# Cross-attention ramp: the first pair's query products from x before its normalisation

### What does this kernel compute?

```python
mu = jnp.mean(input, axis=(1, 2), keepdims=True)      # one mean and variance for each sample
var = jnp.var(input, axis=(1, 2), keepdims=True)
xn = (input - mu) * jax.lax.rsqrt(var + EPS)
xn = xn * gamma[None, :, None] + beta[None, :, None]
q = jnp.einsum('oc,ncs->nos', Wq, xn) + bq[None, :, None]
kv = jnp.einsum('od,nds->nos', Wkv, context) + bkv[None, :, None]
...
att = jax.nn.softmax(jnp.einsum('nhqc,nhkc->nhqk', q * scale, k * scale), axis=-1)
y = jnp.einsum('nhqk,nhkc->nhqc', att, v)
...
out = jnp.einsum('co,nos->ncs', Wo, y) + bo[None, :, None]
return input + out
```

### What was edited?

The four query products of the first pair are made of x times gamma, before its statistics are known. The inverse deviation of each sample enters as the scale, and the mean, beta and bq enter as a bias, when a product is moved out of PSUM. The four products stand in the ramp, in banks of their own; qq 2 and qq 3 ride no more, and z 4 moves from ride 9 to ride 6. The second pair's statistics are taken inside the first units, and POOL normalises its x after unit 5. The fold weights are one transfer, the first sample's context and the first pair's x go first, and the averaging matrix is written on the chip instead of being loaded. Of the 18 fillers ahead of the products 7 stay.

```diff
-FIELDS0 = [("block", P), ("gamma", 1), ("beta", 1), ("wq", HP * CC), ("wk", HP * CC), ("bq", 2 * HP),
+FIELDS0 = [("gamma", 1), ("beta", 1), ("bq", 2 * HP), ("wq", HP * CC), ("wk", HP * CC),
...
-PARTS0 = [0, OFF0["wq"][0], OFF0["wv"][0], WIDTH0]
+PARTS0 = [0, OFF0["wv"][0], WIDTH0]
...
+    block_mean = banks[0][:, 0:1]
+    sample_var = banks[0][:, 2:4]
+    sample_mean = banks[1][:, P:P + 2]
+    early_fold = banks[1][:, P + 2:P + 2 + 3 * HP].rearrange("p (v k) -> p v k", k=3)
+    block_mean1, block_var1 = banks[7][:, 0:1], banks[7][:, 1:2]
+    qk_fold0 = [b[:, 0:CC] for b in (banks[1], banks[4])]
+    qk_fold = [b[:, 0:HP * CC].rearrange("p (v c) -> p v c", v=HP) for b in unit_banks[1]]
...
-    RIDES = {0: ("qq", 2), 1: ("qq", 3), 2: ("z", 0), 3: ("z", 1), 4: ("z", 2), 5: ("z", 3), 6: ("qq", 4), 7: ("qq", 5),
-             8: ("qq", 6), 9: ("z", 4), 10: ("qq", 7), 11: ("z", 5), 12: ("z", 6), 13: ("z", 7)}
+    RIDES = {2: ("z", 0), 3: ("z", 1), 4: ("z", 2), 5: ("z", 3), 6: ("z", 4), 7: ("qq", 4),
+             8: ("qq", 5), 9: ("qq", 6), 10: ("qq", 7), 11: ("z", 5), 12: ("z", 6), 13: ("z", 7)}
...
+    def early(s, v):
+
+        return banks[((7, 5), (2, 3), (4, 6), (7, 5))[v][s]][:, 0:C]
+
+    EARLY_BY_DVE = [(1, 0), (1, 1), (1, 3)]
+    EARLY_BY_ACT = [(0, 0), (0, 1), (0, 2), (1, 2), (0, 3)]
+
+    def early_taken(s, v):
+
+        return (EARLY_BY_DVE if (s, v) in EARLY_BY_DVE else EARLY_BY_ACT).index((s, v)) + 1
...
-        sp.dma_start(X[:, :, :], dram["x_dram"].rearrange("(a s) l n -> (s l) a n", s=2)).then_inc(loaded_x, 16)
+        x = dram["x_dram"].rearrange("(a s) l n -> (s l) a n", s=2)
+        context = dram["ctx_dram"].rearrange("b l n -> l b n")
+        sp.dma_start(X[:, 0, :], x[:, 0, :]).then_inc(loaded_x[0], 16)
         for half in range(2):
-            sp.dma_start(cd[HALF[half], :, :], dram["ctx_dram"].rearrange("b l n -> l b n"))\
-                .then_inc(loaded_cd[half], 16)
-        last = slice(*PARTS0[2:4])
-        sp.dma_start(p0[:, last], dram["params0_dram"][:, last]).then_inc(loaded0[2], 16)
-        for loaded in (loaded0[1], *loaded_cd, loaded0[2]):
+            sp.dma_start(cd[HALF[half], 0, :], context[:, 0, :]).then_inc(loaded_cd[0][half], 16)
+        for half in range(2):
+            sp.dma_start(cd[HALF[half], 1:B, :], context[:, 1:B, :]).then_inc(loaded_cd[1][half], 16)
+        sp.dma_start(X[:, 1, :], x[:, 1, :]).then_inc(loaded_x[1], 16)
+        for loaded in (*loaded0, *loaded_cd[1], loaded_x[1]):
             sp.wait_ge(loaded, 16)
         sp.dma_start(shared.shift[:, :, :, :], dram["shift_dram"]).then_inc(loaded_shift, 16)
         sp.dma_start(shared.state[:, :, :, :], dram["state_dram"]).then_inc(loaded_state, 16)
         sp.dma_start(shared.params[:, :], dram["params_dram"]).then_inc(loaded_params, 16)
...
-        pool.wait_ge(loaded0[2], 16)
+        pool.wait_ge(loaded0[0], 16)
+        pool.wait_ge(loaded_x[0], 16)
+        nc.gpsimd.tensor_scalar(xg[:, :], X[:, 0, :], par0("gamma"), 1.0, ALU.mult, ALU.mult).then_inc(xg_ready, 1)
+        pool.wait_ge(loaded0[1], 16)
         nc.gpsimd.tensor_copy(ident[:, :], par0("ident")).then_inc(ident_copied, 1)
+
+        def normalise_x1():
+
+            pool.wait_ge(gn_rstd, 2)
+            nc.gpsimd.tensor_scalar(gn_scale[:, 1:2], rstd1[:, :], par0("gamma"), 1.0, ALU.mult, ALU.mult)\
+                .then_inc(gn_affine, 1)
+            pool.wait_ge(gn_affine, 1)
+            pool.wait_ge(mean_kept, 1)
+            nc.gpsimd.tensor_tensor(shift_neg[:, :], mean1[:, :], gn_scale[:, 1:2], ALU.mult).then_inc(gn_affine, 1)
+            pool.wait_ge(gn_affine, 2)
+            nc.gpsimd.tensor_scalar(gn_shift[:, 1:2], shift_neg[:, :], -1.0, par0("beta"), ALU.mult, ALU.add)\
+                .then_inc(gn_affine, 1)
+            pool.wait_ge(gn_affine, 3)
+            nc.gpsimd.tensor_scalar(xn[:, 1, :], X[:, 1, :], gn_scale[:, 1:2], gn_shift[:, 1:2],
+                                    ALU.mult, ALU.add).then_inc(xn_ready, 1)
...
+            if g == 5:
+                normalise_x1()
...
-        dve.wait_ge(loaded_x, 16)
-        for p in range(PAIRS):
-            nc.vector.bn_stats(stats[:, p, :], X[:, p, :]).then_inc(stats_done, 1)
-        for p in range(PAIRS):
-            dve.wait_ge(stats_done, p + 1)
-            nc.vector.bn_aggr(moments[:, p, :], stats[:, p, :]).then_inc(stats_done, 1)
-        mean, var = moments[:, :, 0], moments[:, :, 1]
-        dve.wait_ge(stats_done, 2 * PAIRS)
+        nc.vector.memset(own[:, :, :], 0.0).then_inc(own_set, 1)
+        nc.vector.memset(block[:, :], 0.0).then_inc(blocks_set, 1)
+        dve.wait_ge(blocks_set, 1)
...
+        dve.wait_ge(loaded_x[0], 16)
+        nc.vector.bn_stats(stats[:, 0, :], X[:, 0, :]).then_inc(stats_done, 1)
+        dve.wait_ge(stats_done, 1)
+        nc.vector.bn_aggr(moments[:, 0, :], stats[:, 0, :]).then_inc(stats_done, 1)
         dve.wait_ge(gn_means, 1)
-        nc.vector.tensor_tensor(offset[:, :], mean, block_mean, ALU.subtract).then_inc(gn_offsets, 1)
+        nc.vector.tensor_tensor(offset[:, 0:1], moments[:, 0, 0:1], block_mean, ALU.subtract).then_inc(gn_offsets, 1)
...
-        nc.vector.tensor_tensor(spread[:, :], spread[:, :], var, ALU.add).then_inc(gn_offsets, 1)
+        dve.wait_ge(own_set, 1)
+        for s, rows in enumerate(HALF):
+            nc.vector.scalar_tensor_tensor(own[rows, 0, s:s + 1], offset[rows, 0:1], offset[rows, 0:1],
+                                           moments[rows, 0, 1:2], ALU.mult, ALU.add).then_inc(gn_offsets, 1)
         dve.wait_ge(qk_folded, 1)
-        nc.vector.tensor_scalar(wqk[:, :, 1, :], qk_fold[1], SCALE, None, ALU.mult).then_inc(wqk_by_dve, 1)
-        dve.wait_ge(gn_rstd, 1)
-        nc.vector.tensor_scalar(gn_scale[:, :], rstd[:, :], par0("gamma"), None, ALU.mult).then_inc(gn_affine, 1)
-        dve.wait_ge(gn_affine, 1)
-        nc.vector.tensor_tensor(shift_neg[:, :], gn_scale[:, :], block_mean, ALU.mult).then_inc(gn_affine, 1)
-        dve.wait_ge(gn_affine, 2)
-        nc.vector.tensor_scalar(gn_shift[:, :], shift_neg[:, :], -1.0, par0("beta"), ALU.mult, ALU.add)\
-            .then_inc(gn_affine, 1)
-        dve.wait_ge(gn_affine, 3)
-        for p in range(PAIRS):
-            nc.vector.tensor_scalar(xn[:, p, :], X[:, p, :], gn_scale[:, p:p + 1], gn_shift[:, p:p + 1],
-                                    ALU.mult, ALU.add).then_inc(xn_ready, 1)
-        dve.wait_ge(bias_folded, 1)
-        for h in range(2):
-            nc.vector.tensor_scalar(qq_bias[HALF[h], :], bias_fold[HALF[h], :, h], SCALE, None, ALU.mult)\
-                .then_inc(qq_bias_ready, 1)
-        dve.wait_ge(qq_bias_ready, 2)
+        nc.vector.tensor_scalar(wqk[:, 1:HP, 1, :], qk_fold[1][:, 1:HP, :], SCALE, None, ALU.mult)\
+            .then_inc(wqk_by_dve, 1)
+
...
+            dve.wait_ge(early_folded, group)
+            cols = slice(2 + 3 * first if first else 0, 2 + 3 * last)
+            nc.vector.tensor_copy(early_kept[:, cols], banks[1][:, P:P + 2 + 3 * HP][:, cols]).then_inc(bias_folded, 1)
+            dve.wait_ge(bias_folded, group)
+            nc.vector.scalar_tensor_tensor(early_const[:, heads], kept[:, heads, 2], SCALE, kept[:, heads, 1],
+                                           ALU.mult, ALU.add).then_inc(early_bias_ready, 1)
+            nc.vector.scalar_tensor_tensor(early_shift[:, heads, :], means, -1.0, gammas, ALU.mult, ALU.mult)\
+                .then_inc(early_bias_ready, 1)
+            dve.wait_ge(early_bias_ready, done + 2)
+            dve.wait_ge(gn_rstd, 1)
+            nc.vector.tensor_tensor(early_bias[:, heads, :], early_shift[:, heads, :], by_sample, ALU.mult)\
+                .then_inc(early_bias_ready, 1)
+            dve.wait_ge(early_bias_ready, done + 3)
+            nc.vector.tensor_tensor(early_bias[:, heads, :], early_bias[:, heads, :], consts, ALU.add)\
+                .then_inc(early_first, 1)
 
...
+            dve.wait_ge(qq_full, v + 1)
+            dve.wait_ge(early_first, 2 if v else 1)
+            nc.vector.tensor_scalar(qq[:, s, v, :], early(s, v), rstd[:, s:s + 1], early_bias[:, v, s:s + 1],
...
+        def moments1():
...
+            dve.wait_ge(loaded_x[1], 16)
+            nc.vector.bn_stats(stats[:, 1, :], X[:, 1, :]).then_inc(stats_done, 1)
+            dve.wait_ge(stats_done, 3)
+            nc.vector.bn_aggr(moments[:, 1, :], stats[:, 1, :]).then_inc(stats_done, 1)
+
+        def spread_of_1():
+
+            dve.wait_ge(gn_means, 2)
+            nc.vector.tensor_tensor(offset[:, 1:2], moments[:, 1, 0:1], block_mean1, ALU.subtract)\
+                .then_inc(gn_offsets, 1)
+            dve.wait_ge(gn_offsets, 4)
+            nc.vector.scalar_tensor_tensor(spread1[:, :], offset[:, 1:2], offset[:, 1:2], moments[:, 1, 1:2],
+                                           ALU.mult, ALU.add).then_inc(gn_offsets, 1)
+            nc.vector.tensor_tensor(mean1[:, :], moments[:, 1, 0:1], offset[:, 1:2], ALU.subtract)\
...
-        take_qq(0)
```

(207 more changed lines are left out.)

52 lines of the change are left out of this document (18 added, 34 removed).

### Where does the old version spend its time?

How to read it: one execution, slowest core, us unless ns; L and a number is a source line. 1 busy time by engine, 2 the same in 40 slices (tenths; PEclk the granted TensorE clock), 3 DMA queues, 4 the chain that set the end, 5 groups by cost and what they waited for, 6 DMA issues and landing times.

```text
span 119.1 us, 2574 instructions; the slowest of 8 cores (115.6 to 119.1 us)
## 1 busy us (share of the span) xinstructions
PE 103.3 (87%) x924; PEld 70.2 (59%) x924; DVE 86.4 (73%) x207; ACT 64.6 (54%) x206; POOL 48.3 (41%) x94
## 2 busy tenths in 40 slices
PE   6999979999999999998886988999998397884990
PEld 2355867767747575766544545676867344451880
DVE  0346889787988979697954445975999997368852
ACT  4022688979697959797693071027254005604830
POOL 0000175747375685757474000151988682000000
PEclk9999999999999999999997699999999959999999
DMA  1990999960000000000000000000000000000002
GB/s 49 233 190 24 171 303 298 345 241 0 0 6 0 0 3 6 0 0 6 3 0 0 6 0 0 0 0 0 3 0 0 0 6 0 0 0 0 0 0 88
DMA packets 1980, 5.89 MB, mean 49 GB/s; under 512 B 432, under 2 KB 1584, under 8 KB 1840
## 3 DMA queue, kind: packets, MB, share of 16 engines
q1 hardware_dynamic: 1680, 5.40, 16.1%
q10 hardware_dynamic: 288, 0.33, 1.4%
HBM read 5.47 MB, written 0.26 MB: 48 GB/s over the span
## 4 chain that ended last, share of the span: by engine, by line
PE 51%; DVE 18%; ACT 9%; issue 8%; POOL 6%; DMA 5%; ACTq 0%; DVEq 0%
PE bank L777 13%; PE bank L760 6%; PE bank L1270 5%; POOL probs L400 5%; DMA params_sb<-params_dram 5%; ACT probs L591 4%; PE bank L731 4%; DVE neg_max L466 3%; PE bank L246 3%; PE bank L148 3%; PE bank L1362 2%; DVE xj L1007 2%; DVE pT L497 2%; PE bank L1442 2%; PE bank L707 2%
## 5 line engine op out<-in xcount | busy, mean ns | idle before, releaser
L400 POOL TENSOR_SCALAR probs<-probs,recip 128x256 f32<-128x256 f32 x64 | 29.6, 478 | 21.5 <-DVE recip L472 21.3
L591 ACT ACTIVATE probs<-bank,neg_max 128x256 f32<-128x256 f32 x64 | 29.8, 495 | 4.0 <-DVE neg_max L466 4.0
L731 PE MATMUL bank<-cd,qq 64*128 64x256 f32 x128 | 23.4, 384 | 0.3 <-ACT qq L599 0.2
L466 DVE TENSOR_REDUCE neg_max<-bank 128x2 f32<-128x512 f32 x32 | 21.0, 679 | 2.1 <-PE bank L731 1.2
L777 PE MATMUL bank<-pT,z 128*64 128x256 f32 x128 | 17.7, 415 | 0.4 <-ACT pT L617 0.3
L731 PEld LDWEIGHTS bank<-cd,qq 64*128 64x128 f32 x128 | 16.4, 187 | 1.5 <-ACT qq L599 0.6
L760 PE MATMUL bank<-ident,probs 64*128 64x64 f32 x256 | 13.0, 229 | 4.3 <-POOL probs L400 4.2
L497 DVE COPY pT<-bank 128x512 f32<-128x512 f32 x16 | 11.0, 687 | 7.2 <-PE bank L760 7.0
L760 PEld LDWEIGHTS bank<-ident,probs 64*128 64x128 f32 x256 | 10.7, 138 | 9.0 <-POOL probs L400 4.8
L591 ACT ACTIVATION_READ_ACCUMULATOR probs<-bank,neg_max 128x1 f32 x64 | 14.4, 226 | 0.0
L777 PEld LDWEIGHTS bank<-pT,z 128*64 128x64 f32 x128 | 8.7, 144 | 7.6 <-issue 3.1
(11 more groups left out here) (143 smaller groups left out, 162.1 us busy)
## 6 DMA issues: line engine op xcount, KB each, us to landing
params_sb<-params_dram SPq DMA_DIRECT2D x1, 3888.0 KB, 16.4
cd<-ctx_dram SPq DMA_DIRECT2D x2, 256.0 KB, 7.3
params_sb<-params_dram SPq DMA_DIRECT2D x1, 322.5 KB, 7.6
params_sb<-params_dram ACTq DMA_DIRECT2D x1, 260.0 KB, 5.6
X<-x_dram SPq DMA_DIRECT2D x1, 256.0 KB, 3.6
out_dram<-X SPq DMA_DIRECT2D x2, 128.0 KB, 1.7
params_sb<-params_dram ACTq DMA_DIRECT2D x1, 65.0 KB, 3.4
state_sb<-state_dram SPq DMA_DIRECT2D x1, 32.0 KB, 3.1
```

Of the source, the lines that this page charges most:

```text
L400: nc.gpsimd.tensor_scalar(row, row, recip[:, s, n:n + 1], 1.0, ALU.mult, ALU.mult)\
L466: nc.vector.tensor_reduce(neg_max[:, s, 2 * h:2 * h + 2], shape3(scores(g, h)), mybir.AxisListType.X, ALU.max, negate=True).then_inc(max_r ...
L591: nc.scalar.activation(probs[:, s, h, q, :], scores(g, h)[:, q * C:(q + 1) * C], ACT.Exp, bias=neg_max[:, s, n:n + 1], accum_out=sums[:, s ...
L731: ins = nc.tensor.matmul(scores(g, h)[:, q * C:(q + 1) * C], qq[HALF[h], m, v, q * P:(q + 1) * P], cd[HALF[h], m, :], start=True, stop=True)
```

### How fast was the old version?

| | before |
|---|---|
| time, median | 121.51 us |
| the profiled execution's own time | 120.89 us |
| its span, slowest core | 119.1 us |
| spans of the 8 cores | 115.6 to 119.1 us |
| PE busy | 103.3 us (87%) |
| DVE busy | 86.4 us (73%) |
| ACT busy | 64.6 us (54%) |
| POOL busy | 48.3 us (41%) |

### What was expected?

The prediction took the ramp's chain of waits up to the first score as the bound: about 0.9 us ahead near 17 us, less 0.4 for POOL and small matmuls, 0.5 us net, giving 121.0 us, range 119.6 to 122.3.

### Faster or slower?

New time over old: 1.043, so slower.

The changed kernel takes 126.94 us against 121.51 us before: the ratio is 1.043, with a 95% interval from 1.038 to 1.048. It is slower by 5.4 us. The ratio leaves out executions in which one half of the chip ran slower, so it isn't quite the quotient of the two medians. Its profiled execution has a span of 124.3 us on the slowest core, again core 5 (119.1 us before), and 120.8 to 124.3 us over the cores.

What follows compares the result with a forecast made beforehand.

Steps and rivals of the forecast that it cites:

- Weights early: Start of the ramp: fold weights, sent first and competing with only a 128 KB half of X, land near 5.3 us, not 6.8.
- The first score at about 10.3 us, 0.8 earlier: End of the ramp: from weights at 5.3 us through folds, statistics and biases, the first score comes at about 10.3 us.
- The sum: Ramp from 5.3 us: 0.4 fold, 1.2 ACT, 0.7 PE mean, fold and variance, 0.5 Ln and Exp, 2.2 biases and handovers.
- the strongest way to the other side: Ramp: PE, losing eleven of eighteen fillers, falls to half clock, ending near 122.8 us; slower by over 2% given 0.05.
- Kept busy at a granted clock of 1.00: Ramp of the kernel before: fillers were taken to keep PE busy at a granted clock of 1.00.
- Small folds: Ramp: ACT and moments copies stand ahead of them; PE's mean, fold and variance together were given 0.7 us.
- Rides off DVE, 0.66 us gained: After the first score: DVE no longer evacuates ride 1 with product qq 3, which gives 0.66 us more.
- Second pair's statistics, 0.6 + 0.4 us: Inside the units: statistics take 0.6 us back on DVE; POOL's normalising and small matmuls are charged 0.4 us.

### Why was the prediction wrong?

The forecast was 121.0 us, with 119.6 to 122.3; measured were 126.94 us. The largest single cause is that the new ramp loses TensorE's clock: with 7 of 18 fillers left, PE does the ramp at half rate on the slowest core, and the first row maximum comes at 15.28 us instead of 12.24 us, 3.0 us of a lag of 6.7 us at the last unit. In the same execution the four cores that had full rate for a part of the ramp have their first maximum at 12.6 to 13.6 us, the four without it at 15.3 to 15.7 us. The rest of the lag is the second pair's statistics inside the units (2.2 us) and a further fall of the clock near 20 us (about 1.3 us on the cores that have it). About 1.5 us of the lag is regained behind the units, where the slowest core of the kernel before had a fall of the clock that this one lacks; nothing in the forecast stood for that.

- **Weights early: they came early, and bought nothing.** I took them to land at 5.3 us instead of 6.8; the folds began at 4.3 us. But with 7 fillers four of eight cores were not at full rate before 16 us, and the other four, to begin with, only from about 5 to 8 us. With 13 fillers in front and none later, the folds began at 5.6 us on core 5, at full rate, and the first score at 11.17 us; before the change it began at 11.07 us.
- **"The first score at about 10.3 us, 0.8 earlier": the step that failed.** The sum gave 5.0 us from the landing of the weights to the first score, a path of waits for ACT, DVE and short PE work, all at full rate. It had no term for the query products and the small folds on PE, and PE turned out to be the path: from the first fold to the first score it never waited. At full rate that took 11.17 - 5.58 = 5.6 us, 0.6 us more than the sum; at half rate it took 12.92 - 4.29 = 8.6 us, 3.6 us more. Worked out from these two, an estimate for the changed ramp at full rate from 4.3 us is a first score at 9.9 us. I had half rate as the strongest way to the other side and priced it at 122.8 us, with 5% for any loss of over 2%. The kernel before with the same 7 fillers and nothing else changed took 123.29 us (ratio 1.016, 1.006 to 1.026), so the risk was there in the old order too. The condition was right; the price was much too small, and so was the 5%.
- **"Kept busy at a granted clock of 1.00": misread.** The 1.00 in the row from 4.33 us on is partly the reading ahead of the first recorded change. The first ten fillers of the kernel before took 0.45 us each and its last six 0.245 us, so its ramp began at half rate too, up to 5.6 us at least, and only from the folds on was it fast.
- **Small folds: no term in the sum.** The old bias folds, 16 pieces, took 0.63 us. The new ones load weights of 64 or 128 columns for every one or two columns of output: three heads took 3 x 0.52 = 1.6 us at full rate and 2.5 us at half rate, all of it on the chain between two products. And they count as busy time, but on core 2 the clock fell while PE did them.
- **Rides off DVE, 0.66 us gained: not seen.** With the second pair's statistics left out and no fall of the clock, units 0 to 3 took 8.2 us, against 8.0 us before. With the rides gone PE stood idle instead: 0.67 and 0.71 us ahead of the first transposes with fillers back, 0.24 and 0.35 us in the kernel before. And with all fillers back the clock fell near 20 us on all eight cores.
- **Second pair's statistics, 0.6 + 0.4 us: undersized.** They cost 2.2 us: left out of the changed kernel, units 0 to 8 of core 0 took 24.8 us instead of 27.0 us, and the ratio went from 1.043 to 1.026. POOL's part alone, left out beside the fillers, took 1.0 us off units 5 to 8 (10.8 instead of 11.8 us). I had charged 0.4 us for it and the small matmuls; its four dependent operations lasted 1.56 us and PE waited for the last one.
- **One core stood for eight.** The time is that of the slowest core. In the changed kernel the first maximum lies between 12.6 and 15.7 us, as a core's clock happens to rise or not. I worked with one core's rows.

What isn't settled: the price of the ramp's order at full rate without fillers can't be had, as fillers make the rate. Putting all eleven back brought full rate to the folds, products and first scores of all eight cores, and yet the ratio only went from 1.043 to 1.040, within the noise: the fillers stand in the chain, 1.46 us for the last six, and a later fall of the clock took the rest. So the clock explains when the first units start, but giving it back by fillers doesn't give the time back. That the later fall costs 1.1 to 1.4 us rests on comparing cores with and without it; when fillers took the fall away, the time did not come back.

### What carries over to other kernels?

Before work is moved ahead in a ramp, ask at which clock TensorE will do it: here an input that arrived before the engine was at full rate gained nothing, and the eleven fillers that look like waste were worth 1.6% to the kernel before. Judge the clock by the length of equal matmuls, not by a busy bar or by the granted clock alone, and on every core, since the slowest of eight sets the time. Add up the engine's own work along the new path, short matmuls too, and not only the waits between engines. Work put "where the engine is idle" still costs its full latency if it is a chain of dependent operations that the bottleneck waits for at its end.

### What was not expected of the hardware?

- The granted clock reads 1.00 on core 5 from 5 to 17 us while equal matmuls took about twice their usual time (folds 0.038 us each against 0.022, eight score pieces 2.32 us against 1.13 with fillers).
- The clock fell while PE showed hardly a gap: on core 2 at about 8 us after 3.00 busy us of 3.00, and on core 1 with 13 fillers in front at about 10 us, both in a run of matmuls with one or two columns. What in that run let it fall was not isolated.
- The same program on eight cores splits into cores that rise early (24 folds in 0.58 us, four cores) and cores that don't (0.92 us, four cores). Even with all 18 fillers in the ramp one core of one profiled execution stayed at half rate to 13.5 us.
- Each fall of the clock behind the units goes with about 1.5 us: 57.0, 58.6 and 60.1 us from the last unit to the end with none, one and two.
- With idle time filled near 18 us, PE stood 1.24 us at 21.9 to 23.1 us on one core, with no releaser in the profile.
